# High part of chunk 2 in the last twelve shared tiles: VectorE in place of ScalarE

### What does this kernel compute?

```python
x = x + gnn(_layernorm(x), adj, W, a)          # graph attention, 8 batches of 1024 nodes
x = x + ffn(_layernorm(x), Wr, W1s, ...)       # mixture of experts, below

# D, F, E, K = 128, 512, 8, 2
shared = gelu(x @ W1s + b1s) @ W2s + b2s
rw = softmax(x @ Wr)
topw, topi = top_k(rw, K)
topw = topw / sum(topw)
mask = sum(one_hot(topi, E) * topw)
h = gelu(einsum('bsd,edf->bsef', x, W1p) + b1p)
priv = einsum('bsef,efd->bsed', h, W2p) + b2p
routed = einsum('bsed,bse->bsd', priv, mask)
return shared + routed
```

### What does the change do?

The rule that tells which engine makes the high part loses its clause on the last twelve tiles. Both engines' programs and their semaphore counts follow from this rule.

```diff
     def act_high(k, c):
-        return c % 2 == 1 or (c == 2 and k >= TAIL)
+        return c % 2 == 1
```

### What did one profiled run look like?

One profiled execution on the slowest core, in us unless ns is written; L12 is line 12 of the kernel. 1 busy time (PEld: TensorE's weight loads), 2 busy tenths in 40 slices (PEclk: granted clock), 3 DMA queues, 4 the chain that ended last, 5 costly groups with the idle time before them and its releaser, 6 DMA issues.

```text
span 692.6 us, 12249 instructions
## 1 busy us (share of the span) xinstructions
PE 595.3 (86%) x3772; PEld 496.6 (72%) x3772; DVE 479.1 (69%) x1172; ACT 465.9 (67%) x792; POOL 389.9 (56%) x403
## 2 busy tenths in 40 slices
PE   3687979798989997678796999999999999987896
PEld 2687979787878895456675777777777777765665
DVE  4298586574839687554866576767676767668996
ACT  3758768786764655554665587768776878784775
POOL 5035248787876777721477755555555555666320
PEclk9999999999989999798999899999999999998999
DMA  8699487887957323602668767676766667247751
GB/s 181 191 229 154 126 248 199 262 205 237 234 199 157 114 69 104 210 16 77 215 204 290 249 225 231 230 223 234 229 214 223 222 207 253 84 137 254 216 165 65
DMA packets 51482, 131.29 MB, mean 190 GB/s; under 512 B 11896, under 2 KB 16682, under 8 KB 49370
## 3 DMA queue, kind: packets, MB, share of 16 engines
q1 hardware_dynamic: 40026, 96.67, 42.8%
q0 software_dynamic: 11392, 33.85, 19.9%
HBM read 110.94 MB, written 38.15 MB: 215 GB/s over the span
## 4 chain that ended last, share of the span: by engine, by line
PE 19%; DVE 17%; ACT 10%; issue 7%; DMA 4%; SPq 2%; POOL 1%; DVEq 0%; ACTq 0%
DVE hl L1250 5%; ACT hf L960 5%; PE bank L713 5%; PE bank L715 5%; PE bank L714 5%; PE bank L764 4%; ACT hh L793 4%; DMA wst<-wsplit 3%; DVE adjm L1260 3%; DVE xl L1227 2%; DVE hh L1248 2%; DVE res L1265 1%; ACT wraw L973 1%; POOL xrows L533 1%; SPq L391 1%
## 5 line engine op out<-in xcount | busy, mean ns | idle before, releaser
L1250 DVE TENSOR_TENSOR hl<-hf,hh 128x512 fp32r<-128x512 f32 x220 | 160.2, 728 | 105.6 <-ACT hh L793 101.5
L574 POOL DMA_INDIRECT yrows<-adjm,yslot x156 | 159.4, 1022 | 111.9 <-DVE adjm L1260 71.3
L960 ACT ACTIVATE hf<-bank,wst 128x512 f32<-128x512 f32 x156 | 107.5, 689 | 81.1 <-PE bank L715 77.1
L533 POOL DMA_INDIRECT xrows<-xn,sslot x128 | 126.7, 990 | 52.3 <-issue 36.8
L649 PE MATMUL bank<-WhA,PT 128*128 128x129 f32 x1024 | 136.2, 286 | 14.9 <-DVE PT L1047 12.3
L649 PEld LDWEIGHTS bank<-WhA,PT 128*128 128x128 f32 x1024 | 124.6, 197 | 21.3 <-DVE PT L1047 15.9
L1047 DVE SCALAR_TENSOR_TENSOR PT<-R,Bc,bank 128x1024 f32<-128x1024 f32 x64 | 81.1, 1278 | 51.9 <-ACT R L883 37.2
L883 ACT ACTIVATE R<-crow,nBc,Dc 128x1024 f32<-128x1024 f32 x64 | 77.8, 1231 | 32.0 <-DVE PT L1047 28.5
L793 ACT ACTIVATE hh<-hf 128x512 fp32r<-128x512 f32 x122 | 77.1, 632 | 3.9
L713 PE MATMUL bank<-hh,wst 128*128 128x512 f32 x156 | 69.0, 442 | 0.0
L960 ACT ACTIVATE hf<-bank,bw 128x512 f32<-128x512 f32 x64 | 43.5, 680 | 35.0 <-PE bank L715 34.9
(11 more groups left out here) (176 smaller groups left out, 1076.0 us busy)
## 6 DMA issues: line engine op xcount, KB each, us to landing
wst<-wsplit SPq DMA_DIRECT2D x78, 514.0 KB, 3.8
adjm<-in_adj_dram POOLq DMA_DIRECT2D x16, 1024.0 KB, 13.0
xs<-xrows SPq DMA_DIRECT2D x39, 264.0 KB, 4.9
wsplit<-wst SPq DMA_DIRECT2D x8, 1024.0 KB, 11.1
adjm<-yrows SPq DMA_DIRECT2D x16, 512.0 KB, 5.2
res<-in_x_dram SPq DMA_DIRECT2D x8, 512.0 KB, 6.6
crow<-crows SPq DMA_DIRECT2D x8, 512.0 KB, 4.0
xcols<-x2T SPq DMA_DIRECT2D x8, 512.0 KB, 3.2
```

What stands on the lines that cost most here:

```text
L533: pool.indirect_dma_start(xrows, bass.IndirectOffsetOnAxis(ap=sslot[:, q, c, t:t + 1], axis=0), xn2[:, q, t, :], None).then_inc(s_scat[b], 16)
L574: pool.indirect_dma_start(yrows, bass.IndirectOffsetOnAxis(ap=yslot[:, i % NM, t:t + 1], axis=0), ys[:, i % NYS, t, :], None, bounds_check ...
L960: act.activation(hf[:, g % 3, :], hps[g % NC][:, :], ACT.Gelu, bias=bias(k, 0, c)).then_inc(s_hf, 1)
L1250: dve.tensor_tensor(hl[:, c, :], hf[:, g % 3, :], hh[:, c, :].bitcast(F32), ALU.subtract).then_inc(s_hl, 1)
```

### How long did it take before?

| | us |
| --- | --- |
| median of three executions (lowest, highest) | 695.52 (695.08, 696.36) |
| the profiled execution, its own time | 694.38 |
| its span in the profile | 692.6 |
| busy in the span: TensorE, VectorE, ScalarE, GpSimd | 595.3, 479.1, 465.9, 389.9 |
| busy from 600 to 620 us: TensorE, VectorE, ScalarE | 18.78, 12.94, 16.26 |
| busy from 640 to 660 us: TensorE, VectorE, ScalarE | 17.71, 18.45, 14.97 |
| busy from 660 to 680 us: TensorE, VectorE, ScalarE | 18.52, 17.88, 16.34 |

### Did it help?

Run time stayed within half a per cent, up by 0.40%.

The changed kernel is slower: 697.55 us against 695.14 us, the medians of twenty executions each. The ratio estimated from all of them is 1.0040 (the medians alone give 1.0035), with an interval from 1.0027 to 1.0053, or 1.9 to 3.7 us.

The account below looks back on a forecast made before the run. A loop through all engines was taken to pace the last twelve tiles: plus 2.25 to 3.25, minus 0.65, gives 1.6 to 2.6 us, lowered for VectorE's idle time to plus 1.4 us: 696.9 us, range 694.9 to 698.9.

Parts of the forecast that it names:

- Quiet tiles: Last-stage tiles without GpSimd pair additions: hl could start at 607.70 instead of 607.79, gaining 0.09 us each, some five giving 0.45 us.
- The last tile: The last quiet tile, which has no xl: forecast to gain about 0.2 us.
- The sum: Over the last twelve tiles: plus 2.25 to 3.25 us, minus 0.65 us, so 1.6 to 2.6 us more.
- the five tiles with additions: Last-stage tiles where GpSimd adds pairs: hl starts as xl ends, so the cast adds 0.45 us each, 2.25 us together.
- The 1 us more for a slow cast: GpSimd's long burst around 631 us slows every VectorE operation; the cast there may cost 1 us more, making 3.25 us.
- VectorE's idle time: Was to absorb part of the 1.6 to 2.6 us sum, leaving a forecast of plus 1.4 us.
- The other side: GpSimd additions fall elsewhere, xl is mostly fast, all twelve tiles gain 0.1 to 0.2 us: 693.8 us; no separate chance given.

### Why was the prediction right, and where its sum was off?

The main cause of the loss is that VectorE's added cast stands in tiles in which GpSimd's pair additions slow VectorE down: there its time isn't hidden, and it moves VectorE's operations against the additions. With the cast in tiles 5 to 9 alone, where the additions run, the kernel took 1.0036 of the time before (1.0024 to 1.0049), 2.5 us more. With the cast everywhere but there it took 0.9986 (0.9968 to 1.0004). With the additions cut to one column, which leaves out the second expert's rows, the changed kernel took 684.03 us and the old one with the same cut 685.42 us: no loss. The intervals of these two overlap; in their profiles the twelve tiles are 1.30 us shorter with the cast. So the loss needs both, the cast and the additions. How it splits between the cast's own time and the slower operations around it isn't shown.

- Quiet tiles were to gain 0.09 us, not the 0.63 us of ScalarE's copy: right. From one of VectorE's row write-backs to the next they take 6.57 us instead of 6.66 us, since the cast has to wait behind xl. The last tile and the write-backs behind it gave 0.3 us where 0.2 us was forecast.
- The sum counts some five quiet tiles, some five with additions and the last one. That is eleven of twelve: the fourth, in which GpSimd's first additions start, was left without a term of its own. In two of three profiles of the changed kernel they slowed the cast and hl of chunk 2, so that the fourth tile took 8.6 us; in three of four profiles of the kernel before it took 7.65 us and in one 6.66 us.
- In the five tiles with additions the cast was to come on top with its whole 0.45 us: right in place. In the first profiles of both kernels hl, or now the cast, follows xl in these tiles without a wait. It isn't what a tile costs in all, though: from write-back to write-back the five differ by +0.45, -0.14, +0.05, +1.23 and -0.37 us. What comes beside the 0.45 us is which operations an addition meets: in the eighth tile hl took 0.68 us before and 1.76 us after, with the addition at the same moment. The 1 us more for a slow cast in GpSimd's long burst, in the fifth tile, didn't come: the cast took 1.49 us, but hl behind it 0.69 us instead of 1.75 us.
- The forecast went from a sum of 1.6 to 2.6 us down to 1.4 us, because VectorE's idle time was to take back a part. The medians differ by 2.4 us, the ratio says 1.9 to 3.7 us, so 1.4 us is too low. Idle time did take back a part: in tiles 5 to 9 VectorE's was 4.1 us before and 3.7 us after, and 2.4 us with the cast in these tiles alone, against five casts of 0.42 us. What the sum lacks is a term for the moved operations: the time by which VectorE's operations in these tiles were slowed was 11.8 us before, 11.6 us after and 14.8 us with the cast there alone. Over nine profiles with additions it goes from 10.6 to 14.8 us, and to 14.4 us without a cast in these tiles, so what the change adds to it in a usual execution isn't shown.
- The other side was that the additions fall elsewhere and all tiles gain. They do fall elsewhere, but in both directions and in either kernel: the ninth tile took 7.20 us in the first profile before, 8.56 us in another of the same kernel, and 6.83 us after.

What stays open is how the 2.4 us are spread over the tiles in a usual execution. Over the profiles, tiles 5 to 9 take 42.5 us on the mean where ScalarE makes the copy in them (five profiles) and 43.6 us where VectorE casts (four); the fourth tile takes 7.5 and 8.1 us; the rest is 0.8 us shorter in the changed kernel. That is 0.9 us in all, with a spread as large. The two timed halves, 2.5 us more and 1.0 us less, add up to 1.5 us where the whole change gave 1.9 to 3.7 us; the intervals allow both. The timed runs show the whole loss and the half of the stage that holds it; single profiles don't show the amount.

### What carries over to other kernels?

Before an operation is moved to an engine with idle time, look for the loop that sets the pace, and count the operation's time at the place in that loop where it will stand: here 0.63 us less on one engine was worth 0.09 us. If the new engine is slowed by another in some stretch, price the move by that stretch: the same cast gained time in quiet tiles, and with it one tile with additions got 1.2 us longer. A kernel whose transfers land a little differently each time needs timed halves of the change, not one pair of profiles, to say where a loss of 0.4% sits.

### What did the runs show of the hardware beyond that?

In GpSimd's long burst, from 621 to 634 us, eight additions in a row took 12.80 us, 1.60 us each, while one alone takes 1.28 us; beside them eight VectorE operations were slowed, from 0.69 us to as much as 1.77 us, and a cast from 0.42 us to 1.5 us. Eight against eight fits engines that take turns, and both paid. Cutting the additions took 9.75 us from the last stage, though VectorE's row additions never waited for a pair in the profiles before and after.

A part of these 9.75 us is TensorE's clock. In the burst TensorE waited 3.69 us for xl, and when it went on its granted clock was at the lower of its two levels (0.50 from 632 to 636 us before; 1.00 is 2.4 GHz, 0.50 is 1.2 GHz). A matmul then takes 0.63 us instead of 0.39 us, and the sixth tile 9.38 us instead of 6.66 us, with slowed operations in it as well. From the kernel before, TensorE:

```profile
632.69 0.79 PE L713 MATMUL bank<-xh,wsh 128*128 128x512 f32 x1 [3.69 <-DVE xl L1229]
633.28 0.63 PE L714 MATMUL bank<-xl,wsh 128*128 128x512 f32 x1
```

With the additions cut, the clock is 1.00 in the same tiles in both kernels. In two of the nine profiles with additions, one of each kernel, the low clock lasts longer (in one of them another 3.4 us at 0.53, in the seventh tile), which is one reason why single profiles differ so much; in the first pair it is alike.

The same instructions ahead of the last stage took from 593.3 to 598.0 us in eleven profiles, and both ends are from one chip; that is more than any effect of this change.
